# Which of an attention's first loads share the queue with the projection's stores

## The edit

In both projections, a third of the first quad's loads follows the stores of each of chunks 2, 3 and 4; nothing follows those of chunk 5. The loads of the second quad become the first work of the attention's SyncE queue, ahead of the stores of chunks 6 and 7. A full quad has 36 loads of 32 KB, a causal one 16 of 32 to 96 KB; their order among themselves is the same.

```diff
@@ project, SyncE
                 store(sp, 0, k)
                 if k == 2:
                     for c in range(2):
                         sp.wait_ge(stored[c], STORES + 16)
-                if k >= 2:
+                if 2 <= k < 2 + PARTS:
                     early(sp, k - 2)
@@ attend, SyncE
             def load(b, q):
                 load_quad(sp, Q, K, qk_parts, loaded, causal, b, q)
 
+            load(0, 1)
             late_stores(sp)
@@ layer
         def first_loads(qk, loaded, causal):
             def early(sp, n):
-                load_quad(sp, Q, K, qk, loaded, causal, 0, n // 2, (PARTS - 1,) if n % 2 else range(PARTS - 1))
+                load_quad(sp, Q, K, qk, loaded, causal, 0, 0, (n,))
             return early
```

## The program it belongs to

```python
x = x + attn_a(layernorm(x), w_qkv, w_proj)        # rotary, causal
x = x + ffn(layernorm(x), router_w, w1_all, w2_all)  # 8 experts, top 2
x = x + attn_b(layernorm(x), wq, bq, wk, bk, wv, bv, wo, bo)  # full
x = x + ffn(layernorm(x), router_w, w1_all, w2_all)

# in both attentions, per batch and head:
att = softmax(mask(q @ k.T) * D ** -0.5)
y = att @ v            # then heads joined, and y @ w_out
```

## Baseline

| | |
|---|---|
| median of 3 runs | 1682.47 us (1682.02 to 1682.5) |
| profiled execution: time, span | 1680.64 us, 1678.8 us |
| TensorE (PE) busy | 1549.4 us, 92% |
| VectorE (DVE) busy | 1371.7 us, 82% |
| ScalarE (ACT) busy | 1139.6 us, 68% |
| GpSimd (POOL) busy | 309.8 us, 18% |
| mean granted TensorE clock | 0.953 |

### Its profile

One profiled execution on the slowest core, in us unless ns is written; L12 is line 12 of the kernel. 1 busy time (PEld: TensorE's weight loads), 2 busy tenths in 40 slices (PEclk: granted clock), 3 DMA queues, 4 the chain that ended last, 5 costly groups with the idle time before them and its releaser, 6 DMA issues. The chain is left out here.

```text
span 1678.8 us, 35085 instructions
## 1 busy us (share of the span) xinstructions
PE 1549.4 (92%) x12160; PEld 666.4 (40%) x12160; DVE 1371.7 (82%) x3197; ACT 1139.6 (68%) x2360; POOL 309.8 (18%) x785
## 2 busy tenths in 40 slices
PE   5599999999999989984799999999999999998998
PEld 3334444444444257652123333333333333323766
DVE  6698887888878258885799999999999999943787
ACT  4417666766767767754048887788778877887776
POOL 5613333333333411123002000000000000000110
PEclk9859999999999999987579999999999999999999
DMA  5421111111111000017911111111211111000000
GB/s 155 142 68 31 37 54 32 54 37 33 58 32 31 3 1 1 0 20 121 175 22 31 31 31 30 31 30 31 30 30 31 30 31 26 7 3 1 13 19 19
DMA packets 100860, 65.60 MB, mean 39 GB/s; under 512 B 62729, under 2 KB 85513, under 8 KB 100705
## 3 DMA queue, kind: packets, MB, share of 16 engines
q1 hardware_dynamic: 100704, 63.60, 16.8%
HBM read 46.00 MB, written 17.56 MB: 38 GB/s over the span
## 5 line engine op out<-in xcount | busy, mean ns | idle before, releaser
L1125 DVE TENSOR_REDUCE ab_maxima<-ab_psA 128x1 f32<-128x512 f32 x1024 | 631.7, 683 | 7.5 <-PE ab_psA L1193 6.8
L1097 ACT ACTIVATE ab_weights<-ab_psB 128x512 f32<-128x512 f32 x1024 | 527.9, 603 | 131.5 <-PE ab_psB L1238 131.1
L1097 ACT ACTIVATE aa_weights<-aa_psB 128x512 f32<-128x512 f32 (+3 forms) x768 | 315.7, 505 | 142.7 <-PE aa_psB L1238 142.6
L1125 DVE TENSOR_REDUCE aa_maxima<-aa_psA 128x1 f32<-128x512 f32 (+3 forms) x640 | 365.9, 630 | 40.9 <-PE aa_psA L1193 40.2
L1193 PE MATMUL ab_psA<-K,Q 64*128 64x512 bf16 x1024 | 271.2, 403 | 23.5 <-DVE ab_maxima L1106 20.6
L1238 PE MATMUL ab_psB<-Q,K 64*128 64x512 bf16 x2048 | 274.7, 378 | 0.6
L1261 PE MATMUL ab_psO<-ab_weights,ab_values 128*9 128x512 f32 x2048 | 267.8, 595 | 0.4 <-ACT ab_weights L1097 0.4
L1193 PEld LDWEIGHTS ab_psA<-K,Q 64*128 64x128 bf16 x1024 | 77.4, 94 | 310.1 <-DVE ab_maxima L1125 260.6
L1043 POOL TENSOR_SCALAR_AFFINE_SELECT aa_weights<-aa_weights 128x128 f32<-128x128 f32 x512 | 141.8, 295 | 293.4 <-ACT aa_weights L1097 284.9
L1193 PE MATMUL aa_psA<-K,Q 64*128 64x512 bf16 (+3 forms) x768 | 191.9, 342 | 0.5 <-DVE aa_maxima L1125 0.4
L1238 PE MATMUL aa_psB<-Q,K 64*128 64x512 bf16 (+3 forms) x1536 | 190.2, 326 | 1.7 <-ACT aa_weights L1097 0.4
(11 more groups left out here) (150 smaller groups left out, 1445.2 us busy)
## 6 DMA issues: line engine op xcount, KB each, us to landing
Q<-q_parts_b SPq DMA_DIRECT2D x288, 32.0 KB
K<-k_parts_b SPq DMA_DIRECT2D x288, 32.0 KB
Q<-q_parts_a SPq DMA_DIRECT2D x64, 96.0 KB
K<-k_parts_a SPq DMA_DIRECT2D x64, 96.0 KB
q_parts_a<-qk_split SPq DMA_DIRECT2D x24, 128.0 KB, 2.6
k_parts_a<-qk_split SPq DMA_DIRECT2D x24, 128.0 KB, 2.4
q_parts_b<-qk_split SPq DMA_DIRECT2D x24, 128.0 KB, 2.9
k_parts_b<-qk_split SPq DMA_DIRECT2D x24, 128.0 KB, 3.2
```

What stands on the lines that cost most here:

```text
L1097: act.activation(weights[:, weight_slot(unit), 0:n], psB[:, unit % SCORE_SLOTS, 0:n], ACT.Exp, scale=SCALE).then_inc(exp_done, 1)
L1125: dve.tensor_reduce(maxima[:, s].rearrange("p (j t) h -> p j t h", t=KB)[:, j:j + pairs, qt, half:half + 1], bank[:, 0:pairs * n].rearrang ...
```

## Forecast, written ahead of the run

At the hand-over the store queue, SyncE's issuing of loads, was taken as the limit, not compute. The full attention keeps 7 us, the causal one 4: 1682.5 - 11 = 1671.5 us, between 1666 and 1677.5.

## Timing with the edit

About level: a run takes 0.2% less time than it did.

The changed kernel takes 1679.51 us (median of 20 runs, 1674.92 to 1683.01), the kernel before 1682.97 us (20 runs); the ratio is 0.998, 95% interval 0.9973 to 0.9987. It is faster by 0.2%, or 3.5 us. The forecast was 11 us.

The account below looks back on a forecast made before the run.

Parts of the forecast that it names:

- The hand-over: Projection to attention: 24 fewer loads ahead of the awaited store bring it about 8.2 us earlier in full, 4 in causal.
- The second quad isn't missed: Attention start: second quad's keys are first wanted some 40 us later, after the first quad's maxima, so TensorE doesn't wait.
- The rows of maxima: Full attention, before the scores: the rows go out 5.6 us late, costing about 1 us.
- The hiding: Full attention: further maxima on TensorE hide all but about 1 us of the rows' 5.6 us lateness.
- The late issue: Full attention: SyncE is done near 848.8, the maxima are there at 843.2, so the rows go out 5.6 us late.
- The landing of the rows: Full attention, the rows' store: the prediction gave no term for its landing, only for when SyncE is done.
- The causal attention: Causal start: eight of 24 loads leave the stretch ahead of the store; 4 us of 5 counted, and 4 kept.
- The way to a slower time: Both attentions: hand-over doesn't move, rows come 12.3 and about 9 us later, TensorE waits 8 and 4; 1694 us, slower 0.06.
- the main sum: Full attention, SyncE's queue ahead of the rows: 8.2 us taken off, 12.3 added, so SyncE is done near 848.8.

## Review

### Why the prediction of 11 us missed

The main cause of the small gain: the first exchange of the maxima's rows, a store to DRAM and its read back, stands in SyncE's queue behind the third quad's loads, and by putting the second quad's loads between the hand-over and those the change made the exchange come due before they have been issued and carried out. TensorE waits 10.06 us for it in the full attention and 1.88 us in the causal one. With the third quad's loads put behind the exchange both waits vanish, and the kernel takes 1669.55 us, ratio to before 0.9921 (0.9897 to 0.9945), against 0.998 of the change; the same reordering in the kernel before changes nothing (1.0001, 0.9987 to 1.0014).

- **The hand-over: right.** The prediction held that the store that the projection's last split waits for was late only because SyncE was issuing loads, 24 fewer of which bring the hand-over 8.2 us forward in the full attention and some 4 us in the causal one. From chunk 2's store to the first maxima the changed kernel needs 39.15 us instead of 48.65 in the full attention, 9.50 less, and 35.02 instead of 38.99 in the causal one, 3.97 less.
- **The second quad isn't missed: right.** TensorE doesn't wait for the second quad's loads in any trace.
- **The rows of maxima: wrong, and this is the step that failed.** The prediction charged the full attention about 1 us for them: SyncE done with its loads 5.6 us after the maxima were ready, all but 1 us of it hidden by the further maxima on TensorE. The stretch from the first maxima to the first scores grew by 10.57 us (49.84 to 60.41). The hiding was right: before, the rows were there some 4.5 us ahead of the scores. Two other terms, which follow, were wrong.
- **The late issue, sized too small.** Before, the rows' store goes out 41.87 us after the first maxima (851.39 - 809.52), after the change 50.56 us (846.67 - 796.11): 8.7 us late and not 5.6. The 3 us more are the projection's last stores: behind the second quad's loads they took SyncE from 807.46 to 818.76, 11.3 us, where they had taken 8.0.
- **The landing of the rows: not in the sum at all.** SyncE being done with issuing was taken for the queue being free. It isn't: the store landed 7.87 us after its issue where it had taken 1.45, 6.4 us more, while the loads issued just before it were still carried out (the DMA engines' share is 0.55 from 846.7 to 852.5 us, after SyncE's last load). The three terms make up the loss: 8.7 + 6.4 - 4.5 = 10.6. With 36 DMAs of 1 KB in the loads' place, which hold SyncE as long, the store landed in 2.82 us and TensorE waited 4.86 us, in a kernel of 1674.13 us: by that run half of the full attention's loss is issue, half is what the loads carry. Whether it is their bytes or their number of packets, and how much of the delay they have from the reload of X, which SyncE issues just ahead of them (221 GB/s until 839 us, 86 GB/s from there), no run parts.
- **The causal attention.** The prediction counted no loss there. SyncE was indeed done with its loads about when the maxima were ready: the rows' store went out only 0.9 us late. But the store took 6.25 us to land behind 16 loads, where it had taken 1.44, and 2.48 us of the 3.97 went.
- **The way to a slower time** named the late rows as the cause, but tied them to a hand-over that doesn't move, and its sum is wrong: it has the rows 12.3 us late and leaves out SyncE's 6.7 us of idle time ahead of them, which the main sum does take off. How late the rows are depends on what the change put between the hand-over and them, not on whether the hand-over moves.

The Trainium skill, page "DMA: Bandwidth & Descriptors", section "Queues, rings and completion order", states that on each DMA engine the descriptors of one issuing engine's ring are consumed in ring order. The traces are in line with it: the same small store takes 1.45 us to land on an idle queue, 2.82 behind 36 small loads and 7.87 behind 36 loads of 32 KB.

What stays open: from chunk 2's store to the first maxima the two attentions together gain 13.5 us, from the first maxima to the first scores they lose 13.1, which leaves a gain of 0.4, while the runs show one of 3.5 us (2.2 to 4.5 by the interval). The other 3 us or so are not located. In the traces the changed kernel's lead grows from 2.1 us at the causal scores to 3.9 us at 757 us, through steps that it doesn't touch. That stretch took 642.12 us before and 640.34 after, but 641.99 with the change in the causal attention alone and 639.31 with the change in the full one alone, which comes only behind it; so it looks like drift between executions. With the change in the causal attention alone (ratio 0.9992, 0.9981 to 1.0004) or in the full one alone (0.9994, 0.9984 to 1.0005) no gain is clear. Where the rows' wait is gone, or halved, the sums do agree: the same stretches come to a gain of 14.1 us against 13.4 measured with the third quad's loads behind the exchange, and of 8.3 against 8.0 with the small loads in their place.

### What to carry to other kernels

When transfers are moved behind a hand-over, go through the queue's next duties in program order and ask of each whether it now comes due before what stands ahead of it; a short round trip that an engine waits for goes ahead of bulk loads that are needed tens of microseconds later. An issuing engine's idle time ahead of such a transfer (6.7 us before this change) is a slack that holds for two things, the issuing and the data still queued, and both are to be subtracted: for the first 2.8 of those 6.7 us the DMA engines were still at work. A change that moves an early event and leaves the end alone has to be read from the wait that appeared, not from the page's sums: the shares of busy time didn't move by a per cent, while two slices of TensorE's line did.

### What the runs showed of the hardware

In the full attention a load's issue on SyncE cost the same with little data as with much: 36 of 1 KB took 12.55 us, 36 of 32 KB 12.27 us, some 0.34 us each. That isn't so of every form: the causal attention's 16 loads of 32 to 96 KB took 8.70 us, 16 of 1 KB 5.34. A 24 KB store issued straight behind loads of 32 to 96 KB landed 6.2 to 7.9 us later, against 2.82 us behind loads of 1 KB and 1.4 to 2.0 us with no load issued in the 2 us before it. Through the whole stretch of maxima in the full attention the granted clock was 0.50, the lower level of 1.2 GHz, before the change (809.5 to 859.3 us) and after it (796.2 to 856.5), after TensorE had stood idle for 20.6 us or 15.9 us; an earlier hand-over didn't raise it. VectorE is busy throughout the maxima. The windows of the kernel after show both (window, length; PE, PEld, DVE, ACT, POOL busy; then the granted clock, DMA share, GB/s); the third is the wait for the rows, with the clock still at 0.50.

```profile
805.00:815.00 10.00, 10.00 (x18) 1.71 (x17) 10.00 (x18) 0.00 (x0) 0.00 (x0) 0.50 0.84 113
815.00:825.00 10.00, 10.00 (x17) 1.64 (x17) 10.00 (x18) 0.00 (x0) 0.00 (x0) 0.50 1.20 231
...
845.00:855.00 10.00, 1.46 (x3) 0.20 (x2) 2.59 (x5) 0.00 (x0) 0.00 (x0) 0.50 0.42 64
```
